# Opening turns of a one-core graph-network kernel: reordered ScalarE work, dot products by VectorE alone, a split edge stage, and pairs in place of fours

## What was changed

1. ScalarE, turns up to 1: the count row is read out of PSUM (`row_out_of_psum`) and the fields are spread (`spread`) ahead of `squares`; the copy `xs_hi` moves ahead of the first gate activations.
2. The dot products of chunks 0 to 3 are made by VectorE with one `tensor_tensor_reduce` for each of the 9 or 17 edges of a partition, in place of a product by VectorE and sums shared between ScalarE (two thirds) and VectorE.
3. The loads of the second edge part are all issued in turn -3, behind the attributes of chunk 1 and ahead of those of chunk 2. `edge_part(1)` is cut into `edge_blocks(1)` in turn -1 and `edge_keys(1)` in turn 0.
4. The operand stored four times over is stored twice (`W = 2`), everywhere.
5. A wait on `slots_out` for chunk 2 moves from `table` to the routing.

```diff
+FIRST_DOTS = 4
+W = 2
-        kq = sb("kq", [B, T, 4], BF16)
+        kq = sb("kq", [B, T, W], BF16)
...
 # SyncE
+                if n == 1:
+                    for k in range(4):
+                        edges(k)
                 if n == 2:
-                    edges(0)
-                if n == 3:
                     sp.dma_start(xa[0:B, :, :], x.rearrange("(b p) d -> p b d", p=B)).then_inc(S["ld_x"], 16)
-                if n == 4:
-                    edges(1)
-                    edges(2)
-                if n == 5:
-                    edges(3)
...
 # ScalarE
+                n = i + 3
+                if i <= 1:
+                    if i >= -1:
+                        row_out_of_psum(i + 1)
+                        spread(i + 1)
+                    if n >= 0:
+                        squares(n, range(0, JS[n]))
+                elif n < NC:
+                    squares(n, range(0, min(12, JS[n])))
...
-                if 0 <= m < NC:
-                    act.wait_ge(S["prod_done"], m + 1)
+                if FIRST_DOTS <= m < NC:
+                    act.wait_ge(S["prod_done"], m - FIRST_DOTS + 1)
...
 # TensorE, table(n)
-                if n >= 2:
+                if n >= 3:
                     pe.wait_ge(S["slots_out"], n - 1)
...
 # VectorE
 def quads(a, n):
-                return a.rearrange("p t (a b) -> p t a b", b=4)
+                return a.rearrange("p t (a b) -> p t a b", b=W)
...
                 if i == -2:
-                    edge_part(0)
+                    edge_blocks(0)
+                    edge_keys(0)
...
+                if i == -1:
+                    edge_blocks(1)
...
+                if i == 0:
+                    edge_keys(1)
...
+                    if n < FIRST_DOTS:
+                        for j in range(w):
+                            last = v.tensor_tensor_reduce(attr_buf[n % 2][:, j, :], attr_buf[n % 2][:, j, :], q_n[:, :], 1.0, 0.0,
+                                                          ALU.mult, ALU.add, dots[:, n % 2, j:j + 1])
+                        last.then_inc(S["dots_done"], 2)
+                    else:
...
                 if i == 2:
                     memory_update()
-                    edge_part(1)
```

More of the change, by code:

```diff
@@ L168, in program @@
         sbl_bf = sb("sbl_bf", [B, T], BF16)
-        fq = sb("fq", [B, 2, 7, JM, 4], BF16)
+        fq = sb("fq", [B, 2, 7, JM, W], BF16)
         ftab = sb("ftab", [128, 2, NS, F], BF16)
@@ L173, in program @@
         rank = sb("rank", [B, T])
-        rq = sb("rq", [B, JM, 4], BF16)
+        rq = sb("rq", [B, JM, W], BF16)
         r0_t = sb("r0_t", [B, JM])
@@ L275, in fields @@
         def fields(b, h):
-            first, second = (len(a) * 24 for a in batches(b))
-            return fb[:, b % 2, h * first:first + h * second].rearrange("p (k s f) -> p k s f", k=6, f=4)
+            first, second = (len(a) * 6 * W for a in batches(b))
+            return fb[:, b % 2, h * first:first + h * second].rearrange("p (k s f) -> p k s f", k=6, f=W)
         def edge_dram(a, c, k):
@@ L520, in evict, with row_out_of_psum @@
                     nc.scalar.copy(st_s[u % SLOTS_S][:, first:first + hi - lo, :], ps[:, 0:hi - lo, 0:B]).then_inc(S["set_out"], 1)
+            def row_out_of_psum(n):
+                act.wait_ge(S["table_done"], n + 1)
+                if n >= 2:
+                    act.wait_ge(S["rhs_ready"], n - 1)
+                nc.scalar.copy(tab_s[:, n % 2, :], tab[0:B, :]).then_inc(S["tab_ready"], 1)
+                act.wait_ge(S["tab_ready"], n + 1)
+                nc.scalar.copy(tab, zrow[:, 0:KEYS]).then_inc(S["tab_out"], 1)
             def spread(n):
@@ L528, in spread @@
                     act.wait_ge(S["rhs_ready"], n - 1)
-                nc.scalar.copy(fq[:, n % 2, ALL:, 0:w, :], f_bf[:, :, AT[n]:AT[n + 1]].unsqueeze(3).to_broadcast([B, 4, w, 4]))\
+                nc.scalar.copy(fq[:, n % 2, ALL:, 0:w, :], f_bf[:, :, AT[n]:AT[n + 1]].unsqueeze(3).to_broadcast([B, 4, w, W]))\
                     .then_inc(S["fq_done"], 1)
                 act.wait_ge(S["sims_done"], n + 1)
-                nc.scalar.copy(fq[:, n % 2, 0:ALL, 0:w, :], sim3[:, n % 2, :, 0:w].unsqueeze(3).to_broadcast([B, 3, w, 4]))\
+                nc.scalar.copy(fq[:, n % 2, 0:ALL, 0:w, :], sim3[:, n % 2, :, 0:w].unsqueeze(3).to_broadcast([B, 3, w, W]))\
                     .then_inc(S["fq_done"], 1)
@@ L543, in _ @@
                     evict(i - 3, range(5, SETS))
-                n = i + 3
-                if 0 <= n < NC and i > 0:
-                    squares(n, range(0, min(12, JS[n])))
                 if i == 2:
@@ L556, in _ @@
                     for h, batch in enumerate(batches(b)):
-                        nc.scalar.copy(fields(b, h), slots[:, 0:6, b % 2, batch.start:batch.stop].unsqueeze(3).to_broadcast([128, 6, len(batch), 4]))
+                        nc.scalar.copy(fields(b, h), slots[:, 0:6, b % 2, batch.start:batch.stop].unsqueeze(3).to_broadcast([128, 6, len(batch), W]))
                     nc.scalar.copy(ftab[:, b % 2, :, 0], slots[:, CTL, b % 2, :])
@@ L569, in _ @@
                     last.then_inc(S["dots_done"], 1)
[L570 to L574, removed]
+                if i > 1 and n < NC and JS[n] > 12:
                     squares(n, range(12, JS[n]))
                 if i == 0:
+                    act.wait_ge(S["ld_x"], 16)
+                    nc.scalar.copy(xs_a[:, 0, :, :], xa[0:B, :, :]).then_inc(S["xs_hi"], 1)
                     act.wait_ge(S["gi"], 1)
@@ L588, in _ @@
                     act.dma_start(wtr, wt[:, k * 1024:(k + 1) * 1024]).then_inc(S["wt_in"], 16)
[L589 to L597, removed]
-                    if n >= 2:
[L599 to L602, removed]
+                if 1 < i < NC - 1:
+                    spread(i + 1)
+                    row_out_of_psum(i + 1)
                 b = i - 3
@@ L720, in route @@
                 pe.wait_ge(S["tab_out"], n + 1)
+                if n == 2:
+                    pe.wait_ge(S["slots_out"], 1)
                 for j in range(JS[n]):
@@ L1071, in floor_div, with edge_columns, edge_blocks @@
                 s(v.tensor_scalar(to, t, MAGIC, -MAGIC, ALU.add, ALU.add))
-            def edge_part(k):
+            def edge_columns(k):
                 col = slice(AT[PARTS[k][0][0]], AT[PARTS[k][1][0] + PARTS[k][1][1]])
+                return col, [a[:, col] for a in (dstf, srcf, t2, t9, db, sbl, do, so, cv, tmp, tm2)]
+            def edge_blocks(k):
+                col, (t_dst, t_src, t_2, t_9, t_db, t_sbl, t_do, t_so, t_cv, t_a, t_b) = edge_columns(k)
                 dve.wait_ge(S[("ld_edges", "ld_edges2")[k]], 16 * 8)
-                t_dst, t_src, t_2, t_9, t_db, t_sbl, t_do, t_so, t_cv, t_a, t_b = (a[:, col] for a in (dstf, srcf, t2, t9, db, sbl, do, so, cv, tmp, tm2))
                 for n, a in enumerate((t_dst, t_src, t_2, t_9)):
@@ L1090, in edge_part, with edge_keys @@
                 step(v.scalar_tensor_tensor(t_cv, t_so, float(SELF_FROM), t_cv, ALU.is_ge, ALU.mult))
+            def edge_keys(k):
+                col, (t_dst, t_src, t_2, t_9, t_db, t_sbl, t_do, t_so, t_cv, t_a, t_b) = edge_columns(k)
                 step(v.scalar_tensor_tensor(t_src, t_sbl, float(SELF), t_sbl, ALU.is_ge, ALU.add))
@@ L1103, in edge_part @@
                     step(v.tensor_copy(kq[:, run, :].rearrange("p (c j) f -> p c j f", j=JS[c]),
-                                       row.unsqueeze(3).to_broadcast([B, n, JS[c], 4])))
+                                       row.unsqueeze(3).to_broadcast([B, n, JS[c], W])))
                 step(v.tensor_scalar(t_9, t_9, 0.0, 8.0, ALU.max, ALU.min))
@@ L1143, in rank_chunk @@
                 step(v.tensor_tensor(quads(found[:, 0:w, :], 4), quads(one, 4),
-                                     tab_s[:, c % 2, :].rearrange("p (a b) -> p a b", b=4).unsqueeze(1).to_broadcast([B, w, KEYS // 4, 4]), ALU.mult))
+                                     tab_s[:, c % 2, :].rearrange("p (a b) -> p a b", b=W).unsqueeze(1).to_broadcast([B, w, KEYS // W, W]), ALU.mult))
                 step(v.tensor_reduce(r1_t[:, 0:w], found[:, 0:w, :], AXX, ALU.add))
                 step(v.tensor_tensor(rank[:, cols], r0_t[:, 0:w], r1_t[:, 0:w], ALU.add))
-                step(v.tensor_copy(rq[:, 0:w, :], rank[:, cols].unsqueeze(2).to_broadcast([B, w, 4])))
+                step(v.tensor_copy(rq[:, 0:w, :], rank[:, cols].unsqueeze(2).to_broadcast([B, w, W])))
                 if c:
                     dve.wait_ge(S["routed"], c)
-                v.tensor_tensor(quads(lanes[:, 0:w, :], 4), iota_bf[0:B, :].rearrange("p (a b) -> p a b", b=4).unsqueeze(1).to_broadcast([B, w, 32, 4]),
-                                rq[:, 0:w, :].unsqueeze(2).to_broadcast([B, w, 32, 4]), ALU.is_equal)
+                v.tensor_tensor(quads(lanes[:, 0:w, :], 4), iota_bf[0:B, :].rearrange("p (a b) -> p a b", b=W).unsqueeze(1).to_broadcast([B, w, 128 // W, W]),
```

(29 more changed lines are left out.)

## What the kernel has to compute

```python
q = _l2norm(question_emb[0], axis=0)
edge_sim = _l2norm(edge_attr, axis=1) @ q        # one number per edge, 53125 x 128
...
agg   = segment_sum(x[src], dst)                 # layer 0
m_sel = where(edge_type_2 == 0, m_data, m_ctrl)  # layer 1
msgs  = x[src] * edge_sim[:, None]               # layer 2
emb   = edge_embed[clip(edge_type_9, 0, 8)]      # layer 3
```

## Where the time went without the edit

| | |
|---|---|
| median of 3 runs | 1383.81 us (1381.21 to 1385.26) |
| the profiled execution | 1384.73 us, span 1382.9 us, mean granted TensorE clock 0.926 |
| busy over the span | PE 83%, PEld 62%, DVE 58%, ACT 44%, POOL 11% |
| the chain that ended last | PE 48%, DVE 40%, ACT 6%, issue 3%, DMA 2% |
| costliest VectorE groups | L1186 and L1188 (`hot_block`), 50 instructions and 137.9 us each |

### Profiler output for the unedited kernel

How to read it: one execution, slowest core, us unless ns; L and a number is a source line. 1 busy time by engine, 2 the same in 40 slices (tenths; PEclk the granted TensorE clock), 3 DMA queues, 4 the chain that set the end, 5 groups by cost and what they waited for, 6 DMA issues and landing times.

```text
span 1382.9 us, 24179 instructions
## 1 busy us (share of the span) xinstructions
PE 1154.4 (83%) x9844; PEld 860.5 (62%) x9844; DVE 802.0 (58%) x958; ACT 605.1 (44%) x2314; POOL 153.4 (11%) x163
## 2 busy tenths in 40 slices
PE   0135888888898887759689999999999999999985
PEld 0013676676677665647556777777777777767753
DVE  5589999999999999988373003422000132323333
ACT  4664898889898988746411100000000000022232
POOL 1021222222222222223000000000000000000000
PEclk9757899989899999989989999999999999999996
DMA  5532566666656645336635566578888888654430
GB/s 130 115 79 99 187 234 188 223 198 227 194 210 211 221 170 204 123 114 244 250 94 164 166 208 178 161 233 292 294 307 292 308 286 305 215 153 123 134 99 18
DMA packets 131486, 264.48 MB, mean 191 GB/s; under 512 B 19013, under 2 KB 78047, under 8 KB 128345
## 3 DMA queue, kind: packets, MB, share of 16 engines
q1 hardware_dynamic: 126499, 252.87, 55.1%
q10 hardware_dynamic: 4846, 9.64, 3.0%
HBM read 180.89 MB, written 81.60 MB: 190 GB/s over the span
## 4 chain that ended last, share of the span: by engine, by line
PE 48%; DVE 40%; ACT 6%; issue 3%; DMA 2%; SPq 0%; ACTq 0%; DVEq 0%
PE banks L949 38%; DVE arena L1188 8%; DVE arena L1186 8%; DVE arena L1154 6%; DVE arena L1219 4%; DVE arena L1150 2%; DVE r_t L1145 2%; PE banks L764 1%; DMA sim_sum<-arena 1%; PE banks L818 1%; PE banks L872 1%; ACT countsT L505 1%; ACT arena L518 1%; DVE arena L1143 1%; PE banks L989 1%
## 5 line engine op out<-in xcount | busy, mean ns | idle before, releaser
L949 PE MATMUL banks<-arena 125*128 125x375 bf16 (+3 forms) x2600 | 422.5, 323 | 10.3 <-DVE arena L1254 8.3
L949 PEld LDWEIGHTS banks<-arena 125*128 125x128 bf16 (+1 forms) x2600 | 296.7, 115 | 131.5 <-DVE arena L1254 7.3
L744 PE MATMUL banks<-arena 128*128 128x375 bf16 x650 | 223.5, 357 | 90.4 <-issue 31.1
L518 ACT CAST arena<-banks 128x750 bf16<-128x750 f32 (+1 forms) x225 | 167.6, 745 | 90.3 <-PE banks L747 76.6
L627 ACT COPY arena<-banks 128x375 f32<-128x375 f32 (+1 forms) x48 | 17.8, 423 | 346.8 <-PE banks L949 346.8
L746 PE MATMUL banks<-arena 128*128 128x125 bf16 x650 | 154.2, 237 | 0.0
L747 PE MATMUL banks<-arena 128*128 128x125 bf16 x650 | 154.0, 237 | 0.0
L722 PE MATMUL gx<-arena 125*128 125x364 bf16 x425 | 80.3, 347 | 71.9 <-DVE arena L1154 71.8
L1186 DVE TENSOR_TENSOR arena<-iota,countsT 128x4992 bf16<-128x4992 bf16 (+2 forms) x50 | 137.9, 2759 | 3.2 <-PE cnt L751 3.2
L1188 DVE TENSOR_TENSOR arena<-arena,countsT 128x4992 bf16<-128x4992 bf16 (+2 forms) x50 | 137.9, 2758 | 1.7
L744 PEld LDWEIGHTS banks<-arena 128*128 128x128 bf16 x650 | 70.1, 108 | 108.5 <-issue 59.1
(11 more groups left out here) (232 smaller groups left out, 1508.8 us busy)
## 6 DMA issues: line engine op xcount, KB each, us to landing
arena<-sim_sum SPq DMA_DIRECT2D x50, 1562.5 KB, 6.8
arena<-count_all SPq DMA_DIRECT2D x50, 781.2 KB, 4.6
sim_sum<-arena SPq DMA_DIRECT2D x50, 562.5 KB, 2.8
arena<-in_edge_attr SPq DMA_DIRECT2D x24, 952.0 KB
count_all<-arena SPq DMA_DIRECT2D x25, 781.2 KB, 4.4
count_ctrl<-arena SPq DMA_DIRECT2D x25, 781.2 KB, 5.9
arena<-count_ctrl SPq DMA_DIRECT2D x25, 781.2 KB, 4.5
sim_sum<-arena SPq DMA_DIRECT2D x25, 437.5 KB, 2.5
```

The costliest lines, as they stand in the source:

```text
L518: nc.scalar.copy(st_c[b % 2][:, :, lo:hi, :], ps[:, 0:hi - lo, B:3 * B].rearrange("p c (m n) -> p m c n", n=B)).then_inc(S["set_out"], 1)
L744: nc.tensor.matmul(to[:, 0:3 * B].rearrange("p (k n) -> p k n", n=B), hot[:, SRC, i, :], hot[:, HI:CTL + 1, i, 0:B], start=first, stop=Fal ...
L949: last = nc.tensor.matmul(to[h][:, 0:HALF[h]].rearrange("p (b n) -> p b n", n=B), lhs, piece[:, lo:hi, r, :], start=(s == 0 and p3 == 0), ...
```

## Measured

The kernel now needs 1.1% less time.

The changed kernel takes 1367.62 us, the median of 4 runs (1367.08 to 1368.65), against 1382.76 us (1381.21 to 1385.26, 4 runs) for the kernel before beside it. The ratio is 0.9892, 95% interval 0.9879 to 0.9905: 15.1 us or 1.1% less.

A forecast was written before the change was run, and what follows sets the result against it. VectorE was taken as the bound. Edges landing at 39 us plus 63 us of its work put the first `hot_block` at 102 in place of 113.2 us, about 11 us less: 1373 us predicted, range 1365 to 1382.

The forecast's parts named there:

- the change puts those 16.5 us where VectorE mostly waits: Ahead of the first `hot_block`: the second edge part, 16.5 us in series on VectorE, would move into its early waiting time.
- landing at 50 us would bring nothing: Edge loads: the gain is limited by when the second part's edges land; 39 us gives about 11 us less, 50 us none.
- the lighter load on ScalarE: Before the first `hot_block`: the change takes the sums of chunks 1 to 3 off ScalarE, the busier engine in 20 to 60 us.
- The landing: SyncE's queue: four edge arrays behind two attribute loads, from about 8 us on, land at 35 to 42 us; 39 us used.
- the work from there: VectorE from the edges' landing to the first `hot_block`: blocks, keys, dots, ranks, split of x and small things, in sum 63 us.
- A dot product by VectorE: Chunks' dot products on VectorE: estimated 0.2 to 0.3 us an edge, 3.5 to 5 us a chunk against 3.3 us.
- The edge stage's two pieces: VectorE's work on the second edge part after landing: blocks 7 us and keys 8.6 us.
- Pairs: Operand stored twice, not four times: VectorE's rate should not change, 0.55 ns an element; losing a tenth in `hot_block` adds 27 us.

## Looking back

### Why the prediction was right in its time and wrong in its cause

**The time.** 1373 us were forecast, 11 us less, in a range of 1365 to 1382; the kernel takes 1367.62 us against 1382.76 us, 15.1 us less. The side and the range held.

**The main cause.** The kernel gained because VectorE, which sets the end of this stage, waited 17.0 us in place of 29.9 us before its first `hot_block`, which starts at 100.23 us in place of 113.19 us. The waits that went were for ScalarE: 24.6 us for the count row, in three waits, and 5.3 us for a norm. They went because ScalarE now writes the row and spreads the fields ahead of the squares (the first row at 23.37 us in place of 38.02 us), and because VectorE makes the first four chunks' dot products alone. With ScalarE's old order put back in the changed kernel it took 1375.64 us, 8 us more; with the sums shared again 1370.59 us, 3 us more; with fours in place of pairs 1370.38 us, of which the trace shows about 2 us.

**The step that failed** is "the change puts those 16.5 us where VectorE mostly waits", from which the forecast took its gain; the 16.5 us are the second part of the edges' fields, which VectorE works on ahead of its first `hot_block`. With the edge stage alone moved, the kernel took 1394.54 us against 1381.24 us, 13 us slower. With all of the change but the edge stage it took 1366.02 us (ratio 0.9889, interval 0.9866 to 0.9911), no slower than the whole change (0.9892, interval 0.9879 to 0.9905). The idle time was real, but it stood between steps of a chain: VectorE hands a product to ScalarE, ScalarE sums and squares and writes the row, VectorE goes on. Work put ahead of a link delays the whole chain; in the kernel with the edge stage alone moved, the three waits for the count row still sum to 24.6 us, and 16.4 us for the edges' loads come on top. The forecast also said that the gain is limited by when the second part's edges have landed, and that landing at 50 us would bring nothing; with all of the change but the early edge stage VectorE took these edges up at 79.90 us, and the gain was there in full. It named the lighter load on ScalarE in half a sentence, gave it no term, and passed over the new order, the part worth most (8 us) of those taken away alone.

**Why the sum came out close all the same.** It started at the landing of the edges and added VectorE's work with no wait for ScalarE behind it. That is what the new order and the dot products bring about, so their effect was in the sum without being named. As to the cause, that is luck. The landing was forecast at 39 us (35 to 42) and came at 38.6 us; the work from there was forecast as 63 us and took 61.6 us. The first `hot_block`, forecast at 102 us, came at 100.2 us.

**Terms.** A dot product by VectorE was given 0.2 to 0.3 us and takes 0.21 us, 3.6 us for a chunk of 17, where the sum had 4. The edge stage's two pieces were put at 7 and 8.6 us and took 6.5 and 9.2 us. Pairs were said to leave VectorE's rate alone, and do: 5376 elements take 2.96 us either way. The Trainium skill agrees, "Vector Engine (DVE) Microarchitecture Reference", section 5.1: two results a cycle ask for 16-bit operands, unit steps and more than one element in the innermost run, and a pair is enough. The shorter copies by VectorE had no term for the turns behind the first `hot_block`: the copy of the keys falls from 1.64 to 0.90 us once, and a turn from 23.22 to 23.18 us; with fours put back the last `hot_block` came 2.1 us later for this reason.

**The 4 us between 11 and 15.** 1.8 us are the earlier first `hot_block` and 0.7 us the turns behind it. The rest is within the spread of the medians and of the final stretch. There the kernel before ran longer at the lower of TensorE's two clock levels, 1.2 in place of 2.4 GHz, in its profiled execution. Timeline of TensorE, the same 30 matmuls, before and then after:

```profile
1349.31 5.08 PE L818 MATMUL banks<-arena 125*128 125x250 bf16 x30
```

```profile
1336.08 3.55 PE L824 MATMUL banks<-arena 125*128 125x250 bf16 x30
```

In both kernels TensorE had idled 3.88 us shortly ahead of them, and the granted clock behind that wait is 0.50. In the kernel before it is still 0.50 up to 1352.3 us; in the changed kernel it is 0.84 in the first 0.9 us of this row and 1.00 from there. The same happens once more: the 12 matmuls from 1363.09 us take 4.3 us at 0.61, those from 1348.33 us in the changed kernel 2.6 us at 1.00. Together that is about 3 us in a profiled execution. The 30 slow matmuls are also there with the edge stage alone moved (5.04 us) and not with fours in the changed kernel (3.53 us), so they do not hang on pairs or fours. Whether they come by chance or by when the stretch begins was not settled.

**What stays open.** The new order and the dot products were each taken out of the changed kernel, never put alone into the kernel before, so their 8 and 3 us hold beside the early edge stage; how the gain splits without it is not shown. Without the early edge stage VectorE still waits 13.6 us, behind ScalarE, which waits 12 us for the load of x. With x loaded ahead of the edges the time stayed at 1366.35 us, as ScalarE then waited 12 us for the attributes of chunk 3. So the first 60 us hang on what one queue brings in which order, with the early edge stage or without; how much a better order would give was not found.

### What to carry to other kernels

Idle time on the engine that sets the end is free only for work that doesn't delay the next link of the chain which it waits for: ask who released each wait, and shorten that engine's way to the release first. Here the order of one engine's work gave 8 us, and moving 16 us of work into idle time cost 13 us by itself and gave nothing beside the rest of the change. When a sum of work comes out close, check also which waits it left out silently, and which part of the change takes them away. Before early work is scheduled, see when its operands can land: a hidden stage that waits 17 us for its loads is not hidden.

### What the runs showed of the hardware

The second part's edges come in pieces of 17 integers, 68 bytes. While only they were under way, the queue moved 39 GB/s at a DMA share of 0.43, and an array cost it 4.75 us; between 10 and 15 us, with attributes in long rows on their way, it was 227 GB/s at a share of 0.96. The Trainium skill agrees in kind, "DMA: Bandwidth & Descriptors", section Specifications, which wants at least 512 bytes in a transfer for line rate. The load of x is not explained by that alone: its pieces have 512 bytes, and with it loaded ahead of the edges, and one chunk of attributes in the queue, only 119 GB/s came in between 30 and 40 us, at a share of 0.43. In the code the slow loads, x and the edges, each name 125 partitions in one transfer, while the attributes go as 112 and 13. No run changes either alone, so the piece size is not isolated as the cause.

A reduction by VectorE with an accumulator is two instructions in the trace, but the reading (0.08 us) overlaps the next: 128 elements of 32 bits cost 0.21 us from start to start, less than the 0.29 us that ScalarE takes from start to start for the sum alone.

GpSimd's five small operations for the similarities took 1.9 us beside VectorE's accumulating products (45.43 to 47.29 us), and 3.4 us beside and behind one product of 2176 elements in the kernel before (27.21 to 30.57 us), 2.26 us of it in the first, which ended at 29.47 us, just behind VectorE's product (27.05 to 29.41 us).
